# Cross-attention and MLP loads issued a stage ahead, and value products of two steps issued together

### Which function is being tuned?

```python
b, l, _ = hidden_states.shape                     # 8, 256, H = 256
hidden_states = residual + attn_out               # self-attention
ci = rms_norm(hidden_states, ln_post_cross_w)
cq = heads(ci @ cq_w, NH, CHD)                    # 16 heads of 8
ckv = encoder_outputs @ ckv_w                     # 8 x 1601 x 128 -> 256
ck, cv = jnp.split(ckv, 2, axis=-1)
ck, cv = (heads(ck, NH, CHD), heads(cv, NH, CHD))
cctx = sdpa(cq, ck, cv, causal=False)
cctx = cctx.transpose(0, 2, 1, 3).reshape(b, l, CC)
hidden_states = hidden_states + cctx @ cdense_w
mi = rms_norm(hidden_states, ln_post_attn_w)
v_out = jax.nn.silu(mi @ v_gate) * (mi @ v_up) @ v_down
l_out = jax.nn.silu(mi @ l_gate) * (mi @ l_up) @ l_down
hidden_states = hidden_states + jnp.where(vm, v_out, l_out)
```

### What was edited?

The weights of cross-attention and the first batch's encoder rows are loaded at the start of self-attention into tiles that live through both stages; the MLP's norm, gate and up weights are loaded in round HEAD2. In FIRST2 the second batch's encoder rows are loaded ahead of SyncE's key-row copies instead of after them. In FIRST2 and HEAD2 the front work is placed otherwise. The two fills of the value tile with ones move from GpSimd to VectorE. In all rounds, `values` of steps r and r+1 of a 13-step group are issued together, with the second one step (before: two) behind its scores, the 13th alone.

```diff
-def self_attention(nc, g, io):
+def load_encoder(eng, io, enc, b, loaded):
+
+    src = io["ctx_1024"]
+    rows = src[b] if isinstance(b, int) else src[bass.ds(b, 1)].rearrange("a l c -> (a l) c")
+    eng.dma_start(enc[:, 0:KT - 1, :], rows[0:(KT - 1) * P, :].rearrange("(k p) c -> p k c", p=P)).then_inc(loaded, 16)
+    eng.dma_start(enc[0:LAST, KT - 1, :], rows[(KT - 1) * P:LE, :]).then_inc(loaded, 16)
+
+
+def self_attention(nc, g, io, early, cw):
...
+            sp.dma_start(cw.lnw[:, :], io["L0_xattn_ln_post_cross_w"].rearrange("(c p) -> p c", p=P),
+                         allow_slow_non_contiguous=True).then_inc(early.w2, 16)
+            sp.dma_start(cw.wq[:, :, :], io["L0_xattn_cq_w"].rearrange("(c p) n -> p c n", p=P)).then_inc(early.w2, 16)
+            sp.dma_start(cw.wkv[:, :], io["L0_xattn_ckv_w"]).then_inc(early.w2, 16)
+            sp.dma_start(cw.wd[:, :], io["L0_xattn_cdense_w"]).then_inc(early.w2, 16)
+            load_encoder(sp, io, cw.enc, 0, early.enc)
...
-    fronts = {4: ("x", 0), 6: ("q", 0)}
+    at_x = 4 if attend else 8
+    fronts = {at_x: ("x", 0), at_x + 2: ("q", 0)}
     for j in range(NJ):
-        fronts[8 + 4 * j] = ("t", j)
-        fronts[10 + 4 * j] = ("k", j)
+        at_t = 4 * j + (8 if attend else 0 if j < 2 else 4)
+        fronts[at_t] = ("t", j)
+        fronts[at_t + 2] = ("k", j)
         fronts[33 + 4 * j] = ("v", j)
...
-        v = s - 2
+        v = s - 1
         if early if v < TURN else late:
-            put("values", v)
+            r = (v - TURN + STEPS) % 13
+            if r % 2 and r < 12:
+                put("values", v - 1)
+            if r % 2 or r == 12:
+                put("values", v)
...
                 side = 1 - it.parity
-                load_encoder(it.i + 1)
+                if it.kind == BODY2:
+                    load_encoder(sp, io, enc, it.i + 1, early.enc)
...
                 sp.wait_ge(m.kl_ready, NJ * it.i + 2 * NJ)
                 sp.sem_inc(m.rows_begun, 1)
+                if it.kind == FIRST2:
+                    load_encoder(sp, io, enc, 1, early.enc)
                 if it.kind[2]:
                     sp.wait_ge(m.st_ready, STEPS * it.i)
                 for s in range(2, SLOTS):
                     k_rows(sp, side, s)
+                if it.kind == HEAD2:
+                    sp.dma_start(mw.lnw[:, :], io["L0_xattn_ln_post_attn_w"].rearrange("(c p) -> p c", p=P),
+                                 allow_slow_non_contiguous=True).then_inc(ahead.ln3, DMA)
+                    for e, x in enumerate("vl"):
+                        for u, name in enumerate(("gate", "up")):
+                            sp.dma_start(mw.raw_gu[:, e, u], io[f"L0_xattn_{x}_{name}"].rearrange("(c p) n -> p c n", p=P)).then_inc(ahead.gu, DMA)
...
-            for s in range(2):
-                nc.gpsimd.memset(va[s][:, :, :, :], 1.0).then_inc(m.va_ones, 1)
...
+            for s in range(2):
+                nc.vector.memset(va[s][:, :, :, :], 1.0).then_inc(m.va_ones, 1)
             dve.wait_ge(m.rows_init, 5)
```

More of the change, by code:

```diff
@@ L759, in iterations2, with cross_attention @@
     one(Round(B, 0, B // 2, LAST2, *at))
-def cross_attention(nc, g, io):
+def cross_attention(nc, g, io, early, cw, ahead, mw):
     with ExitStack() as ctx:
@@ L767, in cross_attention @@
         acc = ps("acc2", [P, 2, 256])
[L768 to L771, removed]
+        wq, wkv, wd, lnw, enc = cw
         ssq = sb("mean_squares2", [P, T])
@@ L781, in cross_attention @@
         ks = [sb(f"k_rows2_{s}", [P, SLOTS, LE], F32R) for s in range(2)]
-        enc = sb("enc2", [P, KT, CH])
         et = sb("enct2", [P, LE + 1])
@@ L795, in cross_attention @@
         cx = sb("ctx2", [P, L])
-        m = semaphores(nc, ctx, "w2_loaded", "va_ones", "rows_init", "acc_zero", "work_ready", "bank0_free", "bank1_free",
+        m = semaphores(nc, ctx, "va_ones", "rows_init", "acc_zero", "work_ready", "bank0_free", "bank1_free",
                        "bank2_free", "ssq_ready", "eps_added", "rstd_ready", "xs_ready", "xt_part", "cq_split", "qh_ready", "ql_ready", "q_rows_lo",
-                       "q_rows_hi", "enc_loaded", "ck_split", "kh_ready", "kl_ready", "k_rows_begun", "rows_begun", "ks_ready00", "ks_ready01", "ks_ready10", "ks_ready11",
+                       "q_rows_hi", "ck_split", "kh_ready", "kl_ready", "k_rows_begun", "rows_begun", "ks_ready00", "ks_ready01", "ks_ready10", "ks_ready11",
                        "nm_ready", "mh_ready", "ml_ready", "st_ready", "exp_done", "pv_done", "acc_copied", "scale_begun")
@@ L849, in _ @@
         def _(sp):
[L850 to L860, removed]
             def one(it):
@@ L936, in _ @@
         def _(act):
-            act.wait_ge(m.w2_loaded, 4 * DMA)
-            act.wait_ge(m.va_ones, 2)
+            act.wait_ge(early.w2, 4 * DMA)
             act.sem_inc(m.acc_copied, 1)
@@ L993, in one @@
                         act.wait_ge(m.work_ready, ready)
+                        if k == 0:
+                            act.wait_ge(m.va_ones, 2)
                         if k == 0 and it.kind[2]:
@@ L1059, in _ @@
             pe.sem_inc(m.pv_done, 4)
-            pe.wait_ge(m.w2_loaded, 4 * DMA)
+            pe.wait_ge(early.w2, 4 * DMA)
             pe.wait_ge(m.acc_zero, 1)
@@ L1168, in front @@
                     if j == 0:
-                        pe.wait_ge(m.enc_loaded, 2 * DMA * f + 2 * DMA)
+                        pe.wait_ge(early.enc, 2 * DMA * f + 2 * DMA)
                     for a, kt in enumerate(tiles):
@@ L1197, in ff_width, with mlp @@
     return min(FW, FF - FW * i)
-def mlp(nc, g, io, loads, fw):
+def mlp(nc, g, io, loads, fw, ahead, mw):
     with ExitStack() as ctx:
@@ L1203, in mlp @@
         work = ps("work3", [P, RING3, 512])
-        raw_gu = sb("w_gate_up", [P, 2, 2, C, FF])
+        lnw, raw_gu = mw
         raw_d = sb("w_down", [P, FT, 2 * H])
@@ L1209, in mlp @@
         d_lo = sb("w_down_lo", [P, FT, 2 * H], F32R)
-        lnw = sb("ln_mlp_w", [P, C])
         sq = sb("squares3", [P, T, H])
@@ L1223, in mlp @@
         al = sb("act_lo3", [P, FT, L], F32R)
-        m = semaphores(nc, ctx, "ln_loaded", "gu_loaded", "d_loaded", "gu_hi_ready", "gu_hi_act", "gu_lo_ready", "d_hi_ready", "d_lo_ready", "ssq_ready",
+        m = semaphores(nc, ctx, "d_loaded", "gu_hi_ready", "gu_hi_act", "gu_lo_ready", "d_hi_ready", "d_lo_ready", "ssq_ready",
               "eps_added", "rstd_ready", "rex_ready", "xe_ready", "xh_ready", "xl_ready", "work_ready", "work_free",
@@ L1248, in _ @@
         def _(sp):
[L1249 to L1253, removed]
             for e, x in enumerate("vl"):
@@ L1314, in one @@
                     inputs(b + 1, slot(b, FT), FIRST + FT)
-            act.wait_ge(m.ln_loaded, 16)
+            act.wait_ge(ahead.ln3, 16)
             norm(0)
-            act.wait_ge(m.gu_loaded, 64)
+            act.wait_ge(ahead.gu, 64)
             nc.scalar.activation(gu_hi[:, 1], raw_gu[:, 1], ACT.Copy).then_inc(m.gu_hi_act, 1)
@@ L1380, in _ @@
             dve.sem_inc(m.work_free, RING3)
-            dve.wait_ge(m.ln_loaded, 16)
+            dve.wait_ge(ahead.ln3, 16)
             scaled(0)
-            dve.wait_ge(m.gu_loaded, 64)
+            dve.wait_ge(ahead.gu, 64)
             split_hi(nc, gu_hi[:, 0], raw_gu[:, 0]).then_inc(m.gu_hi_ready, 1)
@@ L1857, in build @@
         )
-        self_attention(nc, g, io)
-        cross_attention(nc, g, io)
+        early = semaphores(nc, ctx, "w2", "enc")
+        cw = namedtuple("CrossWeights", "wq wkv wd lnw enc")(
+            wq=sb("wcq", [P, C, CH]), wkv=sb("wckv", [P, 2 * CH]), wd=sb("wcdense", [P, H]), lnw=sb("ln_cross_w", [P, C]),
+            enc=sb("enc2", [P, KT, CH]))
+        self_attention(nc, g, io, early, cw)
         with ExitStack() as rest:
             sb, _ = allocator(nc, rest)
+            ahead = semaphores(nc, rest, "ln3", "gu")
+            mw = namedtuple("GateUp", "lnw raw_gu")(lnw=sb("ln_mlp_w", [P, C]), raw_gu=sb("w_gate_up", [P, 2, 2, C, FF]))
+            cross_attention(nc, g, io, early, cw, ahead, mw)
             loads = semaphores(nc, rest, "w4", "enc0", "enc1")
@@ L1866, in build @@
                 norm_w=sb("norm_w", [P, H]), enc0=sb("memory_0", [P, KT, CH]))
-            mlp(nc, g, io, loads, fw)
+            mlp(nc, g, io, loads, fw, ahead, mw)
             fusion(nc, g, io, loads, fw)
```

### What does the profiler show before the change?

The page is one execution under the profiler, slowest core; times in us unless marked ns, Lnnn a source line. Parts: engine busy times, 40 slices in busy tenths (PEclk is TensorE's granted clock), DMA queues, the critical chain, the costliest instruction groups (busy, mean ns, idle before and its releaser), DMA issues. The chain is left out here.

```text
span 1660.5 us, 32427 instructions
## 1 busy us (share of the span) xinstructions
PE 1386.8 (84%) x11670; PEld 911.2 (55%) x11670; DVE 1049.9 (63%) x1979; ACT 720.2 (43%) x1180; POOL 265.9 (16%) x459
## 2 busy tenths in 40 slices
PE   3688888875389999999989999997599998777876
PEld 3566666653135444444444444443588887656654
DVE  5567766653258888778886888961544443565654
ACT  1122222222007777677777787875312121242332
POOL 4111111104231304022221222000000000000000
PEclk9799999995558999889998999996899999898988
DMA  4111111111323131304130403001200000001110
GB/s 112 39 40 39 39 40 40 41 31 36 59 46 69 26 67 30 63 13 79 17 77 8 83 9 63 2 1 60 86 0 0 0 0 17 24 27 34 44 32 13
DMA packets 66752, 62.50 MB, mean 38 GB/s; under 512 B 19669, under 2 KB 59589, under 8 KB 66629
## 3 DMA queue, kind: packets, MB, share of 16 engines
q1 hardware_dynamic: 52748, 42.59, 11.2%
q0 software_dynamic: 9760, 18.25, 5.0%
q10 hardware_dynamic: 4121, 0.02, 0.1%
HBM read 23.30 MB, written 2.10 MB: 15 GB/s over the span
## 5 line engine op out<-in xcount | busy, mean ns | idle before, releaser
L1026 DVE TENSOR_REDUCE max_parts<-work 128x1 f32<-128x512 f32 x768 | 478.4, 684 | 160.4 <-PE work L1114 157.3
L964 ACT ACTIVATE probs<-st 128x1024 f32<-128x1024 f32 (+1 forms) x416 | 423.0, 1024 | 140.9 <-PE st L1130 139.4
L1148 PE MATMUL acc<-probs,v_cross 128*9 128x256 f32 (+1 forms) x3328 | 270.6, 399 | 5.7 <-ACT acc_sb L972 5.1
L1114 PE MATMUL work<-k_rows,q_rows 24*128 24x512 f32 x768 | 251.7, 510 | 16.9 <-DMA k_rows<-ckt_hi 14.8
L1130 PEld LDWEIGHTS st<-q_max_rows,k_rows 26*128 26x128 f32 (+1 forms) x1664 | 126.0, 188 | 195.9 <-issue 162.5
L1130 PE MATMUL st<-q_max_rows,k_rows 26*128 26x256 f32 (+1 forms) x1664 | 216.2, 338 | 5.2 <-issue 5.2
L1114 PEld LDWEIGHTS work<-k_rows,q_rows 24*128 24x128 f32 x768 | 111.9, 195 | 41.0 <-issue 21.8
L1421 PE MATMUL work<-xt_hi,w_gate_up_hi 128*115 128x256 f32 (+1 forms) x384 | 109.0, 284 | 15.6 <-DVE xt_lo L1342 12.3
L1421 PE MATMUL work<-xt_hi,w_gate_up_lo 128*115 128x256 f32 (+1 forms) x384 | 109.0, 284 | 0.0
L1421 PE MATMUL work<-xt_lo,w_gate_up_hi 128*115 128x256 f32 (+1 forms) x384 | 108.7, 283 | 0.0
L1148 PEld LDWEIGHTS acc<-probs,v_cross 128*9 128x9 f32 (+1 forms) x3328 | 51.7, 89 | 102.1 <-issue 50.2
(11 more groups left out here) (240 smaller groups left out, 2426.2 us busy)
## 6 DMA issues: line engine op xcount, KB each, us to landing
k_rows<-ckt_hi POOLq DMA_DIRECT2D x128, 50.0 KB, 3.0
k_rows<-ckt_hi SPq DMA_DIRECT2D x128, 50.0 KB
enc<-in_ctx SPq DMA_DIRECT2D x8, 768.0 KB
memory<-in_ctx SPq DMA_DIRECT2D x8, 768.0 KB
q_rows<-qkt_hi SPq DMA_DIRECT2D x128, 32.0 KB, 2.4
k_rows<-qkt_hi POOLq DMA_DIRECT2D x64, 64.0 KB, 2.3
q_rows<-cqt_hi SPq DMA_DIRECT2D x256, 8.0 KB
k_rows<-ckt_lo POOLq DMA_DIRECT2D x64, 50.0 KB, 3.0
```

The lines of the kernel that those rows point to most:

```text
L964: nc.scalar.activation(pr[0:rows, n % 4], st[0:rows, n % 2], ACT.Exp, scale=CHD ** -0.5).then_inc(m.exp_done, 1)
L1026: nc.vector.reduce_max(mp[:, half, slot, grp, t, j:j + 1], src[:, :], AX_X).then_inc(bank_free[at.bank], 1)
L1114: last = nc.tensor.matmul(dst[:, :], qr[it.parity][r, 2 * half + slot, t * P:(t + 1) * P], ks[it.parity][r, 2 * half + slot, 512 * j:512 * ...
L1148: last = nc.tensor.matmul(acc[32 * i:32 * i + CHD + 1, col, :], va[side][0:rows, kt, head_of(slot, grp), :], pr[0:rows, n % 4, i, :], star ...
```

### What were the times without the change?

| | before |
|---|---|
| median of 3 runs | 1669.62 us |
| the profiled execution's own time | 1662.36 us |
| its span | 1660.5 us |
| PE busy | 1386.8 us (84%) |
| DVE busy | 1049.9 us (63%) |
| ACT busy | 720.2 us (43%) |
| POOL busy | 265.9 us (16%) |
| mean granted clock | 0.905 |

### Did it help?

The edit cost 5.0% of the run time.

The changed kernel takes 1759.34 us (median of 4 runs, 1743.39 to 1773.59) against 1672.13 us before: ratio 1.0495, 95% interval 1.0392 to 1.0598, slower. The profiled execution took 1767.00 us for a span of 1765.2 us; its mean granted clock is 0.843, where it was 0.905.

A forecast was written before the change was run, and what follows sets the result against it. It saw load waits at stage borders and, in the loop, VectorE's reductions of 1.24 us per step, with TensorE hardly longer without front work. Sum: 1670 - 10 - 18 - 35 - 8 - 8 + 2 = 1593 us, 8 in 10 between 1550 and 1634.

The forecast's parts named there:

- the loop's term: Cross-attention loop: pairing value blocks could save 69 us; half credited, 35 us, as VectorE's reductions take 1.24 us per step.
- The 8 us beside it: Cross-attention: 8 us saved because the accumulator's copy gets a step of its own.
- TensorE's own price: Loop: two value blocks back to back cost 0.43 us more than one, saving about 0.36 us per pair.
- The rival: Loop: young exponentials stall TensorE 0.4 us per pair, longer blocks starve VectorE; costs 80 us, near 1700 us; slower: 0.07.
- 10 us at the entry: Cross-attention entry: resident encoder tile and weights take 10 us off the waits for first scaled input and key rows.
- 18 us for the second encoder load: Cross-attention entry: issuing this load ahead of the key-row copies removes 18 us of a 20.3 us wait.
- 8 us at the MLP: MLP start: earlier gate and up weights, with down weights also landing earlier, save 8 us.
- 2 us lost at the start: Kernel start: the added load traffic may cost 2 us.

### Why was the prediction wrong?

It said 1593 us, between 1550 and 1634, with 0.87 on faster; the kernel takes 1759.34 us against 1672.13 us, 5% slower.

**The main cause.** The changed kernel issues the value products of two steps back to back, as a double block, so that four score chunks stand between one block and the next, while the ring that carries chunks from TensorE to VectorE has three PSUM banks. TensorE, which works through its list in order, waits ahead of the block until VectorE has reduced the first chunk and so freed a bank for the fourth (0.75 to 0.79 us at the full clock); VectorE in turn has reduced all its chunks before the first one from behind the block reaches it (it idles 0.24 to 0.76 us). A pair of steps becomes a chain: first chunk 0.58 us, its reduction 0.74, fourth chunk 0.43, block 0.98, together the 2.73 us that it takes. With single blocks, one step behind the scores, and every load of the change kept, the kernel takes 1636.70 us: the pairing costs about 120 us (122 by the medians, some 113 by the ratios 1.0495 and 0.982). With the pairs kept, TensorE's work unchanged and the maximum cut to a quarter of each chunk it takes 1623.09 us, against 1606.34 us for single blocks with the same cut: once the reduction in the chain is short, the penalty nearly goes. It also nearly goes with the pairs kept and only three banks filled per pair, VectorE's reductions as many and as long (1652.67 us), but that edit takes about 0.4 us of TensorE's work from each pair too, so the count of banks by itself rests on the chain in the timeline and was not tested alone.

**The step that failed** is the loop's term, the 35 us credited to the pairs. (The 8 us beside it were for the copy of the accumulator; TensorE's waits for that copy did go, from 10.0 us in 21 cases, 480 to 1090 us, to 0.4 us in 2 in all of cross-attention.) TensorE's own price was right: a double block takes 0.98 us instead of twice 0.55 us, and one idle gap of 0.24 us falls away. What was wrong is to halve the saving because VectorE is close to its limit, as if the worst were no gain, and to leave the bank that the fourth chunk waits for out of the sum. The block before the change was short enough for VectorE to stay fed through it; a block of 0.98 us, with the next chunk behind it, is not. So the term was about 120 us lost instead of 35 us gained. At the full clock a pair of steps without front work takes 2.73 us where two such steps took 2.39 us.

**The rival was half right.** I named the slower case as value products that wait for the exponentials, together with longer blocks that starve VectorE of its three banks, at 1700 us and with a chance of 0.07. The starving of VectorE is what happened. The wait for exponentials is not: in the changed kernel's loop TensorE's value products waited 15.1 us in all for them (48 times, from 480 to 1170 us), before the change 21.9 us (64 times, from 480 to 1090 us), and single blocks at the same distance lose nothing. The price, 0.4 us per pair, was near the full-clock loss of 0.34 us in pairs without front work, though for another wait, and it left out the clock.

**The clock added to the loss.** TensorE's clock, granted at 0.96 of the full speed in the loop before, is 0.81 after; its two levels are 1.2 and 2.4 GHz. At the lower one a pair takes 4.17 us, against 3.42 us for two steps, a loss of 0.75 us instead of 0.34 us. The double blocks by themselves don't lower the clock: with the same blocks and the short maximum the loop's clock is 0.96, and with single blocks and the full maximum 0.97. What lowers it stays open. The waits of full-width score chunks for VectorE's reductions were the obvious candidate, but they don't go with it: in the same 480 us, 540 to 1020 us of each trace, they sum to 1.2 us before the change (clock 0.96), 42.0 us after it (0.81), 18.1 us with the short maximum (0.96) and 6.0 us with three banks filled per pair (0.86). How much of the 120 us is the clock and how much the waits by themselves was not separated. The Trainium skill, "TensorE: Matmul & The Clock Gate", section "A second HAM failure mode: psum-queue depth-cycling", tells of a kernel whose cycling through PSUM banks left TensorE idle for short times between groups of matmuls, so that its clock went up and down; the loop here, which waits for banks and is granted 0.81 on average, looks the same, but the four sums above don't bear out that short waits for a bank are the cause.

**The borders were nearly right in the traces.** Forecast: 10 us at the entry, 18 us for the second encoder load, 8 us at the MLP, 2 us lost at the start. Measured between the traces: 7.2, 13.2, 6.9 and 1.7 us. The encoder load came out smaller because 7.1 us of its wait stayed; the down weights of the MLP didn't land earlier to any use, as ScalarE's wait for them is 16.3 us after 15.9 us. In time the gain is less sure: with the value products left as they were, the loads and the front work alone give 1656.52 us, a ratio of 0.9926 (0.9867 to 0.9984) to the kernel before on the same chip, some 12 us where the traces sum to 25.6; with single blocks one step behind the scores it is 0.982 (0.971 to 0.993), some 30 us.

Two points stay open. Moving one of the four chunks behind the block took 1849.49 us: in a repeating cycle it leaves four chunks between two blocks, so the limit stayed, and why it became worse by another 70 to 90 us isn't known. And with the short maximum 17 us remain between pairs and single blocks, though the intervals of their ratios overlap.

### What carries over to other kernels?

Before grouping work on an engine that also fills a ring of buffers for another engine, count what must pass the ring between two groups: if it is more than the ring has slots, the engines can end up taking turns, and here that lost several times what the saved switches were to give. An estimate for a longer block needs the period of the whole chain (block, next item, its reduction, the item that waits for its slot), not the saving on one engine alone. The Trainium skill, "Perfetto Trace Analysis", section "Optimization Strategy", says that one gap that repeats on an engine that should be full can mean too few SBUF or PSUM buffers; the gap of 0.75 to 0.79 us ahead of the double blocks, at the full clock in pairs without front work, is such a gap.

### What did the runs show of the hardware that was not expected?

TensorE's busy time hides such a loss: in 480 us of the loop it hardly fell (457.6 to 440.7 us), yet the granted clock fell from 0.96 to 0.81 and the matmuls done from 4826 to 4096. And its weight loads pause on both sides of a block of value products: about 0.24 us ahead of it and 0.43 us from its last weight load to the next score load at the full clock, 0.85 us for the latter at the low one. The block's last products still run in that second pause, and no run separates what the change from one kind of product to the other costs by itself.
